# Products without a reader in TensorE's pauses, row transfers in another rhythm, the first stack copies on two queues, and the copy of v on ScalarE

**Profiler page.** One profiled execution on the slowest core, in us unless ns is written; L12 is line 12 of the kernel. 1 busy time (PEld: TensorE's weight loads), 2 busy tenths in 40 slices (PEclk: granted clock), 3 DMA queues, 4 the chain that ended last, 5 costly groups with the idle time before them and its releaser, 6 DMA issues. The chain is left out here.

```text
span 1125.3 us, 33123 instructions
## 1 busy us (share of the span) xinstructions
PE 1006.6 (89%) x10960; PEld 701.3 (62%) x10961; DVE 845.2 (75%) x2678; ACT 707.9 (63%) x1470; POOL 539.6 (48%) x561
## 2 busy tenths in 40 slices
PE   2988999999999999868989979999999999999980
PEld 0444555555555555434545548988999999888970
DVE  5677888888888888888888855567555556998545
ACT  1167778778777778646766755665555555555543
POOL 1124443344444443427888882334666653444333
PEclk9989999999999999979989978999999999999995
DMA  3933323342344323312524322112222223443116
GB/s 106 376 83 106 101 75 90 111 134 72 95 115 125 93 79 90 106 59 86 142 72 127 97 71 56 53 44 57 74 69 71 69 62 92 131 132 104 48 43 168
DMA packets 103559, 109.20 MB, mean 97 GB/s; under 512 B 15664, under 2 KB 84528, under 8 KB 103440
## 3 DMA queue, kind: packets, MB, share of 16 engines
q1 hardware_dynamic: 93840, 88.86, 27.7%
q0 software_dynamic: 8640, 17.97, 4.7%
q10 hardware_dynamic: 960, 0.79, 0.2%
HBM read 58.25 MB, written 44.33 MB: 91 GB/s over the span
## 5 line engine op out<-in xcount | busy, mean ns | idle before, releaser
L1044 ACT ACTIVATE probs<-t_bank 128x512 f32<-128x512 f32 x256 | 153.1, 598 | 155.2 <-PE t_bank L884 103.7
L1201 DVE TENSOR_REDUCE partial_max<-s_bank 128x4 f32<-128x512 f32 x256 | 176.5, 689 | 95.6 <-PE s_bank L890 93.4
L1521 POOL DMA_INDIRECT y_rows<-y_out,y_row x142 | 139.7, 984 | 184.3 <-ACT y_out L1659 173.3
L760 POOL TENSOR_SCALAR_AFFINE_SELECT probs<-probs 128x1024 f32<-128x1024 f32 x128 | 139.8, 1097 | 165.4 <-ACT probs L1044 164.9
L884 PE MATMUL t_bank<-arena 51*128 51x128 bf16 (+2 forms) x1792 | 206.8, 248 | 0.8 <-ACT probs L1044 0.7
L946 PE MATMUL c_bank<-probs,v_aug 128*32 128x128 f32 (+2 forms) x3584 | 186.3, 334 | 5.3 <-POOL probs L760 4.8
L1209 DVE TENSOR_REDUCE partial_max<-s_bank 128x4 f32<-128x512 f32 x256 | 174.3, 681 | 0.0
L1719 PEld LDWEIGHTS y_bank<-w,h_t 128*128 128x128 f32 x1136 | 147.4, 191 | 17.3 <-issue 6.0
L1702 PE MATMUL h_bank<-arena,x_in_t_upper 128*128 x426 | 157.1, 423 | 0.0
L1659 ACT ACTIVATE y_out<-y_bank,y_weight 128x128 f32<-128x128 f32 x142 | 52.2, 367 | 166.7 <-PE y_bank L1719 161.9
L1719 PE MATMUL y_bank<-w,h_t 128*128 x1136 | 150.4, 275 | 3.1 <-ACT h_t L1665 2.3
(11 more groups left out here) (165 smaller groups left out, 1849.9 us busy)
## 6 DMA issues: line engine op xcount, KB each, us to landing
parts<-part SPq DMA_DIRECT2D x96, 128.0 KB, 2.4
arena<-parts SPq DMA_DIRECT2D x128, 96.0 KB
x_in<-x_slots SPq DMA_DIRECT2D x142, 66.0 KB
x_slots<-probs SPq DMA_DIRECT2D x16, 528.0 KB, 6.4
arena<-parts SPq DMA_DIRECT2D x128, 64.0 KB
arena<-y_rows SPq DMA_DIRECT2D x20, 256.0 KB, 3.1
x_t<-in_x_t SPq DMA_DIRECT2D x16, 256.0 KB, 3.3
arena<-parts SPq DMA_DIRECT2D x128, 32.0 KB
```

The costliest lines, as they stand in the source:

```text
L760: pool.affine_select(out=blocks, in_=blocks, compare_op=ALU.is_ge, fill=0.0, base=0, pattern=[[0, PAIR * NT], [1, P]], channel_multiplier= ...
L1044: act.activation(diagonal, t_bank[0][:], ACT.Exp, scale=SCALE).then_inc(t_taken[0], 1)
L1201: nc.vector.tensor_reduce(partial_max[:, half, at, DIAG_CELL::CELLS], s_bank[0][:].rearrange("p (n c) -> p n c", n=NT), AX.X, ALU.max).the ...
L1521: pool.indirect_dma_start(out=y_rows, out_offset=bass.IndirectOffsetOnAxis(ap=y_row[:, t.block(-3):t.block(-3) + 1], axis=0), in_=y_out[t. ...
```

**Timings so far.**

- time, median of 3: 1129.6 us
- profiled execution: time / span: 1127.2 us / 1125.3 us
- mean granted TensorE clock: 0.958
- TensorE matmuls busy: 1006.6 us (89%)
- VectorE busy: 845.2 us (75%)
- ScalarE busy: 707.9 us (63%)
- GpSimd busy: 539.6 us (48%)
- causal masks, two heads each: 128 of 1097 ns each (GpSimd)
- indirect transfers to the expert slots: 128 of 988 ns each (GpSimd)

**Task.**

```python
# x: (16, 512, 128) f32; 16 heads of 8; 8 experts, FFN 512, top 2
def attn(x):
    q, k, v = (split_heads(x @ W + b) for W, b in ((Wq, bq), (Wk, bk), (Wv, bv)))
    scores = where(causal, q @ k.T / sqrt(8), -10000.0)
    return merge(softmax(scores) @ v) @ Wo + bo

def moe(x):                       # tokens T = 8192
    probs = softmax(x @ gate_w + gate_b)
    top_w, top_idx = top_k(probs, 2); top_w /= sum(top_w)
    combine = zeros(T, 8).at[arange(T)[:, None], top_idx].set(top_w)
    h = silu(einsum('td,edf->tef', x, w1)) * einsum('td,edf->tef', x, w3)
    return einsum('ted,te->td', einsum('tef,efd->ted', h, w2), combine)

x = layernorm(x + attn(x))
x = layernorm(x + moe(x))
```

**Change tried.** Six edits. (1) TensorE gets products whose result nobody reads: 24 at the very start, 10 ahead of the first scores, 2 in each of the first 12 steps of turn 16, and 10 at the start of the expert program. (2) GpSimd's indirect transfers to the expert slots come 3 in two steps, not 5 in four. (3) In turn -1 the 24 stack copies are dealt alternately to SyncE's and ScalarE's queue. (4) In turn -1 k is written to a score bank, so that it doesn't wait for the reading of q. (5) ScalarE copies v out of m_bank, at the start of step 12; before, VectorE did it at the end of step 12. (6) ScalarE runs a small Exp ahead of its first wait for data.

```diff
--- before.py
+++ after.py
@@ -73,7 +73,10 @@
 ZERO_COLS = 8 * XC
 ROUTING_SLOTS = {0: (0,), 1: (1,), 2: (2, 3), 3: (4,), 4: (5, 6), 7: (10,), 8: (7,), 10: (12,), 11: (13,), 12: (14,)}
 SCATTER_SLOT = 12
-SCATTERS = (2, 1, 1, 1)
+SCATTERS = (2, 1)
+
+
+WARM_STEP, WARM_PAUSE = 2, 10
 
 W1_TURN, W3_TURN = 2, 4
 IN_REST = 2
@@ -102,7 +105,6 @@
     (8, BEHIND): (("out", -2),),
     (10, BEFORE): (("ranks", None),),
     (11, BEFORE): (("stats", -2), ("moments", -2),),
-    (12, BEHIND): (("v", 0),),
     (15, BEHIND): (("cut1", 0), ("gate", -2),),
 }
 
@@ -115,11 +117,14 @@
     8: (("turn", -2),),
     9: (("keep0", -1), ("part1", 1),),
     10: (("max0", 0),),
+    12: (("v", 0),),
     13: (("norm", -2),),
     15: (("xturn", -2),),
 }
 XPLUS_STEP, REST_STEP, PART2_STEP, RSTD_STEP = 3, 4, 6, 8
 LATE = 6
+
+WARM_FIRST, WARM_SCORES = 24, 10
 ROUTING_TURN = -LATE + 2
 
 
@@ -611,6 +616,19 @@
         return stacks[parity][SIDE * side:SIDE * side + n, i, :]
     M16 = m_bank[:, 0:S // 2].bitcast(BF16)
 
+    def qk_bank(t, name):
+
+        return s_bank[1] if (t.c, name) == (-1, "k") else m_bank
+
+    def copy_stack(eng, par, half, copy):
+        stacks, which, side, row, first, parts = copy
+        n = HALF // PAIR
+        eng.dma_start(
+            stacks[par][SIDE * side + HD * row:SIDE * side + HD * (row + parts), half * n:(half + 1) * n, :],
+            scratch[par, which, first:first + parts, :, side * HALF + half * n:side * HALF + (half + 1) * n, :]
+            .rearrange("n d h t -> (n d) h t"),
+        ).then_inc(stacked[par][half], 16)
+
     def wait_stacks(eng, t, k, half):
 
         eng.wait_ge(stacked[t.parity(k)][half], 16 * len(STACK_COPIES) * (t.half(k) + 1))
@@ -698,13 +716,8 @@
                     if t.has(-1):
 
                         sp.wait_ge(t_ready[2], (H // PAIR) * t.batch(-1) + (half + 1) * (HALF // PAIR))
-                    for stacks, which, side, row, first, parts in STACK_COPIES:
-                        n = HALF // PAIR
-                        sp.dma_start(
-                            stacks[par][SIDE * side + HD * row:SIDE * side + HD * (row + parts), half * n:(half + 1) * n, :],
-                            scratch[par, which, first:first + parts, :, side * HALF + half * n:side * HALF + (half + 1) * n, :]
-                            .rearrange("n d h t -> (n d) h t"),
-                        ).then_inc(stacked[par][half], 16)
+                    for copy in STACK_COPIES[::2] if t.c == -1 else STACK_COPIES:
+                        copy_stack(sp, par, half, copy)
             if t.c == B:
                 sp.wait_ge(s_ready[2], HALF * B)
                 for e in range(E):
@@ -794,7 +807,7 @@
     def pe_misc(pe, t, name, k):
         count = t.misc_count(name)
         b = t.batch(k)
-        if t.steady or count > 1:
+        if count > 1 and (t.c, name) != (-1, "k"):
             pe.wait_ge(m_taken, count - 1)
         if name == "tiles":
             mm = routing.count_tiles(pe, 0, m_bank)
@@ -803,7 +816,7 @@
         elif name in ("q", "k"):
             if name == "q":
                 pe.wait_ge(x_t_loaded[t.parity(k)], 16 * (t.half(k) + 1))
-            mm = pe.matmul(m_bank[:], (wq if name == "q" else wk)[:], x_t[t.parity(k)][:], start=True, stop=True)
+            mm = pe.matmul(qk_bank(t, name)[:], (wq if name == "q" else wk)[:], x_t[t.parity(k)][:], start=True, stop=True)
         elif name == "v":
             for n in range(NT):
                 mm = pe.matmul(m_bank[:, n * D:(n + 1) * D], x_t[t.parity(k)][:, n * P:(n + 1) * P], wv[:],
@@ -845,6 +858,9 @@
             pe_misc(pe, t, name, -2)
 
     def tensor(pe):
+        pe.wait_ge(routing.made, 2)
+        for _ in range(WARM_FIRST):
+            pe.matmul(t_bank[2][:, 0:P], routing.ones16[:], routing.ones16[:], start=True, stop=True)
         pe.wait_ge(first_consts_loaded, 16 * len(FIRST_CONSTS))
 
         def scores(t, s, kk):
@@ -956,7 +972,14 @@
                 pe.wait_ge(consts_loaded, 16 * len(CONSTS))
                 pe.wait_ge(ones_made, ONES)
                 pe.matmul(t_bank[0][:, 0:D], v_bias[:], wo[:], start=True, stop=True).then_inc(bias_ready, 1)
+                for _ in range(WARM_SCORES):
+                    pe.matmul(t_bank[2][:], ident16[:], above[:].rearrange("p n c -> p (n c)"), start=True, stop=True)
             for s in range(H):
+                if t.c == B and s < LAG:
+                    if s == 0:
+                        pe.wait_ge(s_taken[0], H * B)
+                    for _ in range(WARM_STEP):
+                        pe.matmul(s_bank[0][:], ident16[:], k_stack[t.parity(-1)][:, 0, :], start=True, stop=True)
                 scores(t, s, 0 if s >= LAG else -1)
                 if s % GROUP > 0 and t.has(-1):
                     context(t, s // GROUP, s % GROUP - 1)
@@ -977,7 +1000,7 @@
             act.wait_ge(m_ready, count)
             if first_of_qk(name) and (t.steady or t.c + k > 0):
                 act.wait_ge(part3_made, b)
-            act.activation(qk[:, which, :], m_bank[:], ACT.Identity, bias=qk_bias[:, which:which + 1]).then_inc(m_taken, 1)
+            act.activation(qk[:, which, :], qk_bank(t, name)[:], ACT.Identity, bias=qk_bias[:, which:which + 1]).then_inc(m_taken, 1)
         elif name == "part0":
             act.wait_ge(m_taken, max(t.misc_count("q"), t.misc_count("k")))
             if t.steady or t.c + k > 0:
@@ -986,6 +1009,14 @@
         elif name == "part1":
             act.wait_ge(rest_made, b + 1)
             act.activation(part[1][:], rest, ACT.Copy).then_inc(part2_made, 1)
+        elif name == "v":
+            act.wait_ge(m_ready, count)
+            if t.steady or t.c + k >= 2:
+                act.wait_ge(c_ready, NG * (b - 1))
+            heads = m_bank[:].rearrange("p (n r j d) -> p n r j d", r=2, j=GROUP, d=HD)
+            for r in range(2):
+                copy = act.activation(v_aug[t.parity(k)][:, :, r, :, r * SHARED:r * SHARED + HD], heads[:, :, r, :, :], ACT.Copy)
+            copy.then_inc(m_taken, 1)
         elif name in ("keep0", "keep1"):
             keep_context(act, t, k, 2 * int(name[-1]) + 1)
         elif name == "norm":
@@ -1064,7 +1095,15 @@
                 kk = 0 if s >= LAG else -1
                 if t.has(kk):
                     exps(t, kk, (s - LAG) % H)
-
+            if t.c == -1:
+                act.wait_ge(parts_written[t.parity(1)], 16 * 2 * PARTS)
+                for half in range(2):
+                    for copy in STACK_COPIES[1::2]:
+                        copy_stack(act, t.parity(1), half, copy)
+
+
+        act.wait_ge(made, 6)
+        act.activation(turned[:, 0:NT], eps_col[:], ACT.Exp)
         act.wait_ge(first_consts_loaded, 16 * len(FIRST_CONSTS))
         turns(act, B, body)
 
@@ -1109,14 +1148,6 @@
         elif name == "ranks":
             dve.wait_ge(m_ready, count)
             routing.vector(dve, 0, 11, m_bank, m_taken, count)
-        elif name == "v":
-            dve.wait_ge(m_ready, count)
-            if t.steady or t.c + k >= 2:
-                dve.wait_ge(c_ready, NG * (b - 1))
-            heads = m_bank[:].rearrange("p (n r j d) -> p n r j d", r=2, j=GROUP, d=HD)
-            for r in range(2):
-                copy = nc.vector.tensor_copy(v_aug[t.parity(k)][:, :, r, :, r * SHARED:r * SHARED + HD], heads[:, :, r, :, :])
-            copy.then_inc(m_taken, 1)
         elif name[:3] == "ctx":
             n = int(name[-1])
             dve.wait_ge(m_ready, count)
@@ -1689,6 +1720,8 @@
 
     def tensor(pe):
         pe.wait_ge(routing.offsets_made, 1)
+        for _ in range(WARM_PAUSE):
+            pe.matmul(h1_bank[0][:, 0:P], ident[:], ident[:], start=True, stop=True)
 
         def offset(t, k):
             return nc.s_assert_within(
```

**Predicted.** SyncE's queue bounds the start, GpSimd turns 13 to 16, and TensorE's half clock part of turn 16. 4.7 us gained at the start and about 1 us in the rest give 1124 us, 1116 to 1131 us in 8 cases of 10.

**After the run.** The kernel needs nearly the same time, 0.42% less.

The kernel takes 1124.93 us (median of 6 runs, 1123.31 to 1126.37) against 1130.2 us before (median of 6 runs, 1128.55 to 1131.35): ratio 0.9958, 95% interval 0.9946 to 0.9971. The medians differ by 5.3 us; by the ratio it is 4.7 us less (0.42%), and from here on differences between kernels in us are taken from the ratios. The profiled execution spans 1121.6 us against 1125.3 us.

A forecast was written before the change was run, and what follows sets the result against it.

The forecast's parts named there:

- Step 1: At the start, SyncE's queue is the limit; taking 12 of 24 stack copies off it saves 4.7 us.
- the k bank and the early Exp: At the start, these add at most half a microsecond, since VectorE fills memory until 12.1 us anyway.
- Step 2: Turns 13 to 16, GpSimd the limit: ten more transfers ahead, 12.7 us of work, lengthen the stretch by 7 to 8 us.
- Step 3: Turn 16 and the first expert products: 8 to 9 us come back in all.
- Both reasons given for turn 16: Last context product no longer waits 3.85 us for its mask; TensorE may keep 2.4 GHz, 4 us or so less fillers.
- v on ScalarE: Every turn: 0.75 us off VectorE, about as much put before the exponentials; counted zero, give or take 3 us.

**Why the prediction was right, and where it was not.**

The forecast was 1124 us and the kernel took 1124.9 us. The total was right by luck: two errors of about 4 us each, one up and one down, cancelled, and the way to it was half wrong. "Fillers" are below the products without a reader, and a stretch of a turn is cut at GpSimd's addition of the bias in its third step.

**The main cause of the gain is the copy of v, moved from VectorE to ScalarE.** With this edit alone the kernel takes 1125.13 us against 1129.11 us (4.0 us less), and with it alone undone the changed kernel takes 1129.34 us, no better than before (5.6 us more than the changed kernel). The fillers are second, with 3.0 us alone and 3.5 us when those of turn 16 are taken out; each of these figures is uncertain by 1.4 to 2 us, so the order is likely and not certain. Some 3 us of the copy's gain lie in turn 12, in which VectorE also computes the routing and sets the pace: from there to turn 13 it is 55.8 us with the copy on ScalarE and 58.8 us without. The prediction counted "zero, give or take 3 us" for it, since TensorE waits little for VectorE in an ordinary turn. That holds for ordinary turns: TensorE's waits for the maxima between 110 and 460 us are 4.6 us before and 4.8 us after. It took the average turn for all of them. The term was mis-sized by about 4 us. About 1.7 us more lie ahead of turn 12 (three kernels with the copy on VectorE average 469.6 us to there, five with it on ScalarE 467.9 us), but kernels that do the same work up to there differ by 1.5 us, so that part is only indicated.

**A copy of 0.67 us cost more than itself.** In step 12 of turn 12 it also pushed a one-row VectorE operation of 0.19 us to where a GpSimd mask begins, and that then took 1.62 us. This is 1.4 us of the 3 us, and it hangs on how two engines happen to fall together in that step. The Trainium skill, page "SBUF — State Buffer", section "SBUF: two separate sides", says that VectorE and GpSimd share a port pair, which a VectorE operation takes when it runs in a 2-port performance mode or has two inputs in SBUF, and which the engine that starts first holds for its whole instruction. The trace agrees in part: in all three traces with the copy on VectorE the slow operation ends 0.05 to 0.06 us after the mask. But its row starts 0.46 us before the mask's, while a transfer of GpSimd is still under way (512.35 to 513.33 us), so which of the two held it isn't shown. No run here took the mask away from it.

**Step 1, the start: the mechanism failed.** The prediction took SyncE's queue as the limit and gave 4.7 us for 12 copies fewer on it. The queue was freed by 5.7 us and turn 1 began 1.05 us earlier (63.71 against 64.76 us), because the DMA engines were already fully busy (share 1.02 and 1.03 from 40 to 50 us) with the zero transfers, so that the next writes, issued earlier, took 13.2 us instead of 8.4 us. With the whole start put back (no fillers ahead of the first scores, k in the shared bank, all first copies on SyncE's queue, no early Exp) the kernel is 1.2 us slower, which the noise of about 2 us does not tell from nothing. Right was that the k bank and the early Exp bring at most half a microsecond: VectorE's first operation on q and k starts at 12.03 us, not 12.52 us.

**Step 2, GpSimd's denser transfers: right.** Forecast were 7 to 8 us more up to turn 16, 12.7 us of work less about 5 us that fit into idle time. With the old rhythm put back into the changed kernel, turns 12 to 16 take 179.1 us, with the new one 187.2 us, 8.1 us more.

**Step 3, turn 16 gives it back: too large.** Forecast were 8 to 9 us. From the third step of turn 16 to the first expert product it is 22.46 us with the new rhythm and 27.74 us with the old, 5.3 us. The experts give 1.7 us more (444.5 against 446.2 us), and that is the work of the ten fillers ahead of them: six kernels with these take 444.2 to 444.9 us there, one of them with the clock of turn 16 at 0.50, and the two without them 446.2 and 449.5 us. Both reasons given for turn 16 hold: the mask is no longer last, and with the 24 fillers of turn 16 taken out the clock falls to 0.50 and the stretch takes 25.4 us. But each is worth something only beside the other: fillers alone, with the old rhythm, leave the stretch at 27.6 us, as the last mask then keeps TensorE waiting for 5.91 us.

| term, us | forecast | found |
|---|---|---|
| start | 4.7 less | 0 to 1 less |
| denser transfers | 7 to 8 more | 8.1 more |
| turn 16 and experts | 8 to 9 less | 7.0 less |
| v on ScalarE | 0 | 4 to 5 less |

The found terms come to 3 to 5 us less, against 4.7 us by the ratio. The denser rhythm is a net loss even in the finished kernel: without it the kernel takes 1122.01 us (ratio 0.9937), 2.4 us less, just beyond the noise, and the traces show the loss stretch by stretch. v alone (4.0 us) and the fillers alone (3.0 us) nearly make up the 7.1 us that this kernel gains on the one before; it also has the new start.

What stays open: no run has the denser rhythm alone in the kernel before, and none parts the copy's new engine from its new place in the step. Ten transfers of 1.27 us are moved ahead of the third step of turn 16, 12.7 us of GpSimd's time; 8.1 us of them show up there, and 8.7 us of idle GpSimd in turn 16 are the other side. A rhythm that leaves just enough transfers for turn 16 was not tried.

**What to carry to other kernels.**

Look for the one stretch where an engine sets the pace before judging a small operation by its share over all: 0.7 us a turn off VectorE was worth at most 1.7 us in all the turns up to turn 12 together and 3 us in the one turn with the routing. Freeing an issue queue moves little while the DMA engines behind it are full (1.05 us of 5.7 us here); read the DMA share of the stretch before counting issue time. Work spread over a saturated engine should not be moved to where that engine is also the limit in order to free it later: here it paid 8.1 us and returned 5.3 us. And a total that comes out right says little of its terms: here two of four were off by about 4 us each, and only kernels with one part put back or added showed it.

**What the runs showed of the hardware that was not expected.**

The granted clock in the rows reads 1.00 for the first 60 us of the kernel before, and 0.50 from 20 to 60 us after. TensorE was no slower: the product of 512 bf16 columns took 0.61 us at 25.96 us before and 0.61 us at 25.94 us after, against 0.39 us in warm stretches (at 59.49 us before). So before the first change of the clock in a trace, durations tell the level and the 1.00 does not. For the same reason the mean granted clock is lower after (0.948 against 0.958) though turn 16 is warmer. The 24 filler products at the very start did warm TensorE: the first product of k takes 1.02 us after them against 2.07 us before. It was of little use, since VectorE fills memory until 12 us all the same. The ten fillers ahead of the first scores took 4.47 us together and left the first turn at 1.2 GHz, its products as long as before.

In turn 16 TensorE was busy for 4.47 of 5 us at 0.50 without the fillers and kept 1.00 with them at 4.54 of 5 us, so the busy time in these rows doesn't tell by itself which clock one gets.
